# Rotations as two DMAs of every other partition, and moves of squares that alternate between the lower and the upper half of the partitions

### Which function is being tuned?

```python
# x is (1, 2048, 128) float32; 16 heads of 64; everything is float32
qkv = (x @ qkv_w.T).reshape(1, S, 3, H, D)            # q, k, v each (1, H, S, D)
def _rope(t, c, s):
    t1, t2 = t[..., :32], t[..., 32:]
    return concatenate([t1 * c - t2 * s, t1 * s + t2 * c], axis=-1)
q, k = _rope(q, cos, sin), _rope(k, cos, sin)
scores = einsum('bhqd,bhkd->bhqk', q, k) / sqrt(64)
kb = -p * log1p(a * abs(pos_k - pos_q))               # p, a: one number per head
attn = softmax(scores + kb)
x1 = layernorm(x + (attn @ v) @ out_w.T)
out = layernorm(x1 + x1 @ sign(weight).T)
```

### What was edited?

Each rotation is issued as two DMAs in place of four: the rows of `wk` and `wq` are interleaved, so that the two partners of a rotation lie on neighbouring partitions, and one DMA copies the odd partitions of `raw` to the even ones of `rot` and the other the reverse. The interleaved weights come from copies on GpSimd (`pair_up`), which the first projections now wait for, and the tables `sel` and `sel_sin` are laid out to match. The squares of key quarters 1 and 2 exchange their places among the partitions of `pM` (`SPOT`), and the moves of one half of the keys are issued in the order `CROSSING`, in which both the source block and the target block change between partitions 0 to 63 and 64 to 127 from one DMA to the next. `xM` and the mixed buffers of the first and the last unit follow the new order; there the exponential of the second head is done in two instructions, whose sums VectorE adds. In the last unit ScalarE's queue issues the moves of quarters 1 and 3 and SyncE's those of 0 and 2.

```diff
@@ -43,6 +43,9 @@
 RING = 4
 G_BANKS = 3
 
+SPOT = (0, 2, 1, 3)
+CROSSING = ((0, 0), (1, 2), (0, 1), (1, 3), (0, 2), (1, 0), (0, 3), (1, 1))
+
 ROUND = 1.5 * 2.0 ** 23
 ROUND_HI = 1.5 * 2.0 ** 34
 INV_2PI = float(np.float32(1.0 / (2.0 * np.pi)))
@@ -127,6 +130,7 @@
         neg_max = sb("neg_max", [P, 2, 2])
         row_sum = sb("row_sum", [P, RING, 2])
         inv_sum = sb("inv_sum", [P, RING, 2])
+        row_part = sb("row_part", [P, 2, 2])
         freq_c, far_c = sb("freq_c", [P, 1]), sb("far_c", [P, 2])
 
         a_all, p_all, neg_p, inv_p = (sb(n, [P, H]) for n in ("a_all", "p_all", "neg_p", "inv_p"))
@@ -144,6 +148,7 @@
         wv_rows = v_sb[1][:, 0:NPAIR]
 
 
+        wk_land, wq_land = toe[2][:, 0:H * D], toe[2][:, H * D:2 * H * D]
         mixed_first = pM[:, 1, 1].rearrange("p i n q -> p (i n q)")
         mixed_last = raw[(NPAIR - 3) % K_RING][:].rearrange("p a b -> p (a b)")[:, 0:S]
         end = rope_t[:].rearrange("p a b w -> p (a b w)")
@@ -160,7 +165,7 @@
             sem(n) for n in ("angle_in", "p_in", "a_in", "wk0_in", "wq0_in", "xqT_in"))
         xT_in = [sem(f"xT_in{c}") for c in range(4)]
         sel_done, xM_done = sem("sel_done"), sem("xM_done")
-        w1_in = sem("w1_in")
+        w1_in, paired = sem("w1_in"), sem("paired")
         warmed, tables_done, tables_act = (sem(n) for n in ("warmed", "tables_done", "tables_act"))
         wk_in, wv_in, wo_in, ident_in, y_in, fw_in = (
             sem(n) for n in ("wk_in", "wv_in", "wo_in", "ident_in", "y_in", "fw_in"))
@@ -176,7 +181,7 @@
 
         squares, moved = sem("squares"), [[sem(f"moved{b}_{part}") for part in range(2)] for b in range(2)]
         pv_done, o_copied, out_done = sem("pv_done"), sem("o_copied"), sem("out_done")
-        inv_done, y_added = sem("inv_done"), sem("y_added")
+        summed, inv_done, y_added = sem("summed"), sem("inv_done"), sem("y_added")
         stats_done, var_done, std_done = sem("stats_done"), sem("var_done"), sem("std_done")
         sign_done, x1_done, x1_tr, x1T_out = sem("sign_done"), sem("x1_done"), sem("x1_tr"), sem("x1T_out")
         ffn_done, y2_added, y_out = sem("ffn_done"), sem("y2_added"), sem("y_out")
@@ -248,10 +253,8 @@
             wait_for_keys(queue, pair, (0, 1))
 
             queue.wait_ge(k_added, 2 * (pair - 1))
-            for r in range(4):
-                src = r ^ 1
-                queue.dma_start(rot[32 * r:32 * r + 32],
-                                raw[pair % K_RING][32 * src:32 * src + 32]).then_inc(rot_in[0], 16)
+            for x in range(2):
+                queue.dma_start(rot[x::2], raw[pair % K_RING][1 - x::2]).then_inc(rot_in[0], 16)
 
         def rotate_half(queue, pair, half):
             wait_for_keys(queue, pair, (half,))
@@ -259,10 +262,8 @@
                 queue.wait_ge(k_first, half + 1)
             elif pair == 2:
                 queue.wait_ge(k_added, half + 1)
-            for r in range(4):
-                src = r ^ 1
-                queue.dma_start(half_of(rot, half)[32 * r:32 * r + 32],
-                                half_of(raw[pair], half)[32 * src:32 * src + 32]).then_inc(rot_in[half], 16)
+            for x in range(2):
+                queue.dma_start(half_of(rot, half)[x::2], half_of(raw[pair], half)[1 - x::2]).then_inc(rot_in[half], 16)
 
         block = ctx.enter_context(nc.Block())
 
@@ -274,12 +275,12 @@
 
             sp.dma_start(freq_c[:], a["freqs"][:, :]).then_inc(angle_in, 16)
             spread(far_c, "distances", 2, far_in)
-            sp.dma_start(wk[:, 0:P], a["wkT"][:, 0:P]).then_inc(wk0_in, 16)
-            sp.dma_start(wq[:, 0:P], a["wqT"][:, 0:P]).then_inc(wq0_in, 16)
+            sp.dma_start(wk_land[:, 0:P], a["wkT"][:, 0:P]).then_inc(wk0_in, 16)
+            sp.dma_start(wq_land[:, 0:P], a["wqT"][:, 0:P]).then_inc(wq0_in, 16)
             spread(p_all, "bias_p", H, p_in)
             spread(a_all, "bias_a", H, a_in)
-            sp.dma_start(wk[:, P:2 * P], a["wkT"][:, P:2 * P]).then_inc(w1_in, 16)
-            sp.dma_start(wq[:, P:2 * P], a["wqT"][:, P:2 * P]).then_inc(w1_in, 16)
+            sp.dma_start(wk_land[:, P:2 * P], a["wkT"][:, P:2 * P]).then_inc(w1_in, 16)
+            sp.dma_start(wq_land[:, P:2 * P], a["wqT"][:, P:2 * P]).then_inc(w1_in, 16)
             sp.dma_start(ident[:], a["ident"][:, :]).then_inc(ident_in, 16)
 
             def move(u):
@@ -290,25 +291,26 @@
                     sp.wait_ge(pv_done, u - 1)
                 elif u == 1:
                     sp.wait_ge(proj_done, done_at["T", 1, 3])
-                for r in range(4):
-                    if r % 2 == 0:
-                        wait_for_squares(sp, u, r)
-                    for i in range(2 if u == LAST else 4):
-                        if u in TURNED:
-                            sp.dma_start(pM[32 * r:32 * r + 32, u % 2, 0, i].rearrange("p n q -> p (n q)"),
+                for part in range(2):
+                    wait_for_squares(sp, u, 2 * part)
+                    for odd, i in CROSSING:
+                        r = 2 * part + odd
+                        to = 32 * SPOT[r]
+                        if u not in TURNED:
+                            sp.dma_start(pM[to:to + 32, u % 2, :, i].rearrange("p h n q -> p h (n q)"),
+                                         prob_all[32 * i:32 * i + 32, u % 2, :, MV * r:MV * r + MV]
+                                         ).then_inc(moved[u % 2][part], 16)
+                        elif u == 0 or odd == 0:
+                            sp.dma_start(pM[to:to + 32, u % 2, 0, i].rearrange("p n q -> p (n q)"),
                                          prob_all[32 * i:32 * i + 32, u % 2, 0, MV * r:MV * r + MV]
-                                         ).then_inc(moved[u % 2][r // 2], 16)
-                        else:
-                            sp.dma_start(pM[32 * r:32 * r + 32, u % 2, :, i].rearrange("p h n q -> p h (n q)"),
-                                         prob_all[32 * i:32 * i + 32, u % 2, :, MV * r:MV * r + MV]
-                                         ).then_inc(moved[u % 2][r // 2], 16)
+                                         ).then_inc(moved[u % 2][part], 16)
 
             rotate_half(sp, 0, 0)
             for h in range(2):
                 sp.dma_start(wv_rows[D * h:D * h + D], a["wv"][:, h::2, :]).then_inc(wv_in, 16)
             rotate_half(sp, 0, 1)
-            sp.dma_start(wk[:, 2 * P:], a["wkT"][:, 2 * P:]).then_inc(wk_in, 16)
-            sp.dma_start(wq[:, 2 * P:], a["wqT"][:, 2 * P:]).then_inc(wk_in, 16)
+            sp.dma_start(wk_land[:, 2 * P:], a["wkT"][:, 2 * P:]).then_inc(wk_in, 16)
+            sp.dma_start(wq_land[:, 2 * P:], a["wqT"][:, 2 * P:]).then_inc(wk_in, 16)
             rotate_half(sp, 1, 0)
             rotate_half(sp, 1, 1)
             for h in range(2):
@@ -337,29 +339,39 @@
         def _(pool):
             nc.gpsimd.iota(ang[:, 0:W - 1], [[1, W - 1]], 1 - W, 0, allow_small_or_imprecise_dtypes=True).then_inc(counted, 1)
             nc.gpsimd.iota(dist[:], [[1, TOE]], 0, 1, allow_small_or_imprecise_dtypes=True).then_inc(counted, 1)
-            nc.gpsimd.iota(sel[:].rearrange("p (g w) -> p g w", g=4), [[0, 4], [1, 32]], 0, -1,
+            nc.gpsimd.iota(sel[:].rearrange("p (h f x) -> p h f x", h=2, x=2), [[0, 2], [1, 32], [0, 2]], 0, -1,
                            allow_small_or_imprecise_dtypes=True).then_inc(picked, 1)
             pool.wait_ge(picked, 1)
             for c in range(4):
                 rows = slice(32 * c, 32 * c + 32)
                 nc.gpsimd.tensor_scalar(sel[rows, :], sel[rows, :], -32.0 * c, None, ALU.is_equal).then_inc(picked, 1)
             pool.wait_ge(picked, 5)
-            groups = (sel[:].rearrange("p (n g w) -> p n g w", n=2, g=2),
-                      sel_sin[:].rearrange("p (n g w) -> p n g w", n=2, g=2))
-            nc.gpsimd.tensor_scalar(groups[1][:, :, 0], groups[0][:, :, 0], -1.0, None, ALU.mult
-                                    ).then_inc(sel_done, 1)
-            nc.gpsimd.tensor_copy(groups[1][:, :, 1], groups[0][:, :, 1]).then_inc(sel_done, 1)
+
+            def pair_up(first, last, landed, count):
+
+                for to, land, on in ((wk, wk_land, landed[0]), (wq, wq_land, landed[-1])):
+                    pool.wait_ge(on, count)
+                    cut = slice(P * first, P * last)
+                    nc.gpsimd.tensor_copy(to[:, cut].rearrange("p (n f x) -> p n f x", x=2, f=32),
+                                          land[:, cut].rearrange("p (n x f) -> p n f x", x=2, f=32)
+                                          ).then_inc(paired, 1)
+
+            pair_up(0, 1, (wk0_in, wq0_in), 16)
+            nc.gpsimd.tensor_scalar(sel_sin[:, 0::2], sel[:, 0::2], -1.0, None, ALU.mult).then_inc(sel_done, 1)
+            nc.gpsimd.tensor_copy(sel_sin[:, 1::2], sel[:, 1::2]).then_inc(sel_done, 1)
             pool.wait_ge(p_in, 16)
             nc.gpsimd.tensor_scalar(p_all[:], p_all[:], 0.01, None, ALU.max).then_inc(params, 1)
             pool.wait_ge(params, 1)
```

(51 more changed lines are left out.)

### What does the profiler show before the change?

How to read it: one execution, slowest core, us unless ns; L and a number is a source line. 1 busy time by engine, 2 the same in 40 slices (tenths; PEclk the granted TensorE clock), 3 DMA queues, 4 the chain that set the end, 5 groups by cost and what they waited for, 6 DMA issues and landing times. The chain is left out here.

```text
span 254.3 us, 4762 instructions; the slowest of 8 cores (248.6 to 254.3 us)
## 1 busy us (share of the span) xinstructions
PE 227.7 (90%) x1756; PEld 146.0 (57%) x1756; DVE 193.0 (76%) x312; ACT 156.8 (62%) x196; POOL 122.3 (48%) x62
## 2 busy tenths in 40 slices
PE   7896699896999999999999999999997599978982
PEld 3342264372576667565757576666664176738871
DVE  5978487776887786969596969677986588969455
ACT  4489458969468754876397739763966064717031
POOL 8910297447290698059902992099505980000000
PEclk9999679998898989898999988989899688979996
DMA  5569438488889988999799887998898978787700
GB/s 108 137 144 237 106 71 188 104 192 203 202 191 217 215 186 206 223 199 207 163 219 213 184 201 186 227 189 204 204 217 202 207 162 202 181 191 178 179 3 21
DMA packets 26855, 44.94 MB, mean 177 GB/s; under 512 B 5840, under 2 KB 9296, under 8 KB 26192
## 3 DMA queue, kind: packets, MB, share of 16 engines
q1 hardware_dynamic: 25584, 42.90, 74.1%
q10 hardware_dynamic: 1248, 1.74, 2.9%
HBM read 3.59 MB, written 0.13 MB: 15 GB/s over the span
## 5 line engine op out<-in xcount | busy, mean ns | idle before, releaser
L648 DVE CUSTOM_DVE_ANT_0 prob_t<-sc_ps,toe_t 128x1024 f32<-128x1024 f32 x64 | 76.7, 1214 | 39.5 <-PE sc_ps L432 21.2
L878 ACT ACTIVATE prob_t<-prob_t,neg_max_t,neg_p_t 128x2048 f32<-128x2048 f32 x30 | 62.6, 2088 | 47.6 <-DVE neg_max_t L656 47.5
L432 PE MATMUL sc_ps<-raw_t 64*128 64x512 f32 x256 | 73.5, 697 | 13.7 <-DVE neg_max_h_t L648 12.0
L375 POOL TENSOR_TENSOR raw_t<-raw_t,rope_t_t 128x1152 f32<-128x1152 f32 x14 | 36.9, 2633 | 84.5 <-DMA rot_t<-raw_t 84.5
L670 DVE STREAM_TRANSPOSE prob_t<-prob_t 128x1024 f32<-128x1024 f32 (+1 forms) x46 | 70.3, 1554 | 4.4 <-ACT prob_t L878 4.3
L451 PEld LDWEIGHTS o_ps<-pM_t,v_t 128*64 128x64 f32 x1024 | 57.7, 141 | 13.7 <-issue 13.4
L451 PE MATMUL o_ps<-pM_t,v_t 128*64 128x128 f32 x1024 | 61.7, 280 | 1.0 <-DMA pM_t<-prob_t 1.0
L432 PEld LDWEIGHTS sc_ps<-raw_t 64*128 64x128 f32 x256 | 26.0, 209 | 37.3 <-issue 36.3
L396 PEld LDWEIGHTS g_ps<-wv_t,xM_t 128*128 128x128 f32 x256 | 34.6, 209 | 17.4 <-issue 16.3
L396 PE MATMUL g_ps<-wv_t,xM_t 128*128 128x128 f32 x256 | 37.3, 299 | 0.3 <-ACT wv_t L801 0.3
L379 POOL TENSOR_TENSOR raw_t<-raw_t,rot_t 128x1152 f32<-128x1152 f32 x14 | 37.0, 2644 | 1.1
(11 more groups left out here) (94 smaller groups left out, 118.4 us busy)
## 6 DMA issues: line engine op xcount, KB each, us to landing
pM_t<-prob_t SPq DMA_DIRECT2D x224, 128.0 KB, 2.4
rot_t<-raw_t SPq DMA_DIRECT2D x20, 288.0 KB, 4.7
rot_t<-raw_t SPq DMA_DIRECT2D x24, 144.0 KB, 2.5
pM_t<-prob_t SPq DMA_DIRECT2D x24, 64.0 KB, 2.1
xT_t<-xT ACTq DMA_DIRECT2D x4, 256.0 KB, 5.6
v_t<-wv SPq DMA_DIRECT2D x2, 256.0 KB, 4.4
wo_t<-wo SPq DMA_DIRECT2D x2, 256.0 KB, 4.2
pM_t<-prob_t ACTq DMA_DIRECT2D x8, 64.0 KB, 2.0
```

Of the source, the lines that this page charges most:

```text
L375: nc.gpsimd.tensor_tensor(r, r, half_of(cos_t, half), ALU.mult).then_inc(pool_step, 1)
L432: mm = nc.tensor.matmul(sc_ps[:, 2 * h + c], k[rows, qt, HALF:HK], k[rows, half, W * c:W * c + W], start=True, stop=True)
L648: vec.tensor_tensor_reduce(prob[u % 2][h][:, HALF * half:HALF * half + HALF], sc_ps[:, 2 * h:2 * h + 2].rearrange("p a b -> p (a b)"), toe ...
L878: sca.activation(to, scores, ACT.Exp, bias=neg_max[:, u % 2, h:h + 1], scale=neg_p[:, 2 * (u // 2) + h:2 * (u // 2) + h + 1], accum_out=ro ...
```

### What were the times without the change?

| what | before |
|---|---|
| time, median of 2 runs | 256.26 us (255.69 to 256.83) |
| the profiled execution's own time | 256.14 us |
| its span on the slowest core (core 4) | 254.3 us |
| spans of the 8 cores | 248.6 to 254.3 us |
| mean granted TensorE clock of the cores | 0.896 to 0.923 |
| busy: PE / DVE / ACT / POOL | 227.7 / 193.0 / 156.8 / 122.3 us |
| DMA: moved, mean rate | 44.94 MB, 177 GB/s |
| SyncE's queue: packets' time as a share of 16 DMA engines' span | 74.1% |
| moves of 128 KB: count, median from issue to landing | 224, 2.4 us |
| rotation DMAs of 288 KB: count, the same | 20, 4.7 us |
| rotation DMAs of 144 KB: count, the same | 24, 2.5 us |

### Faster or slower?

The edit saved 1.3% of the run time.

| | before | after |
|---|---|---|
| time, median | 256.42 us (10 runs) | 253.06 us (12 runs) |
| ratio, 95% interval | | 0.9871 (0.9833 to 0.9909) |
| profiled execution: its time, its span | 256.14, 254.3 us | 252.77, 251.0 us |
| median span of the cores, die 0 and die 1 | 250.3 and 251.5 us | 249.0 and 248.6 us |
| granted clock of the same | 0.910 and 0.919 | 0.900 and 0.921 |

The kernel is 1.3% faster, about 3.4 us. In some executions the cores of one die were granted a clearly lower clock than those of the other and the kernel took longer; the ratios, and all times in the experiments, leave these out. The page after, slowest core (core 0): busy time of TensorE, packets of SyncE's queue (q1) with their share of the DMA engines' span, and the DMA issues with count, size and microseconds to landing.

What follows compares the result with a forecast made beforehand. TensorE was taken to bound most of the span, the DMA queue close behind; 4.4 us for one stall plus 0.8 for other waits less 0.5 of costs gave 4.7 us, so 251.6 us, between 246.5 and 256.5 us.

Steps and rivals of the forecast that it cites:

- The sum: Whole kernel: 4.4 us for one stall plus 0.8 us for other waits, less 0.5 us of costs, net 4.7 us.
- TensorE bounds the kernel over most of the span, the queue is close behind: Most of the span: TensorE busy 14.00 of 14.00 us and 12.75 of 13.00 us; DMA queue full, sometimes delaying TensorE.
- The gain is the waits for moves: 4.4 us of one stall, 0.8 us of the others: VectorE's waits: stall behind the rotation at 183.98 us, 2.63 + 1.79 us; two others, 1.6 us, come back perhaps by half.
- Neighbouring transfers that touch different halves of the partitions land sooner, by a tenth or more: Moves and rotations: if better overlap follows, they land sooner by an estimated tenth or more, and the waits go.
- Against it 0.5 us for the copies of weights and the split exponentials: Weight copies before the first projection, split exponentials of first and last unit, and an addition: together 0.5 us lost.
- More isn't to be had, since TensorE has no gap left: Full stretches: TensorE has no gap left to give, so no gain beyond the net 4.7 us.
- A fuller TensorE may be granted less clock: TensorE in the full stretches: being busier may lower its granted clock, a limit on the gain; no size given.
- Strided partitions might be slower: Rotations slower, GpSimd copies delay the start, one more stall like that at 197 us: about 261 us; slower: chance 0.06.

Runs made afterwards that it cites:

- the first comparison: The whole change against the kernel before, the runs of the result table: 253.06 us against 256.42 us, ratio 0.9871.

### Why was the prediction right, and where it failed?

The prediction was 251.6 us, 4.7 us less than before, with a range of 246.5 to 256.5 us; measured were 253.06 us, 3.4 us less (ratio 0.9871).

The main cause of what was measured is SyncE's DMA queue. Before the change it issued without a break and passed two units in 26.6 us, of which the rotation of one pair took 3.4 us to issue. The change issues it in 1.2 us. The queue no longer fell behind: it began to wait for VectorE (11.5 us in all on the slowest core, where it had waited 1.4 us), and VectorE stopped waiting for moves (2.1 to 9.1 us on seven cores before, none on any after). With the rotations' part of the change alone the unit fell to 12.04 us and the ratio was 0.9517 (0.9466 to 0.9569); with the moves' part alone the unit stayed over 13 us and the ratio was 0.9873 (0.9795 to 0.9951). That only 3.4 us came of it in the first comparison is due to TensorE's granted clock, as the point on further gains below shows.

The number was met partly by luck. The sum took no account of the clock, and the same change under a higher granted clock gave 241.95 us, 13.7 us less than the kernel before beside it and far below the range.

Point by point:

- **TensorE bounds the kernel over most of the span, the queue is close behind.** Half right. At the granted clock of the first comparison (0.86 to 0.89 on average over units 4 to 11) TensorE needed as much for a unit as the queue, 13.2 to 13.3 us. The two limits lay on top of each other, and a TensorE busy for 14.00 of 14.00 us hid that the queue set the same pace by itself. When the kernel before ran at 0.928 to 0.959 it had idle time on TensorE (21.17 busy of 24 us) and was hardly faster, 255.16 us; and with 0.96 us more of matmuls per unit it was no slower, ratio 0.9994. So the queue was a limit all along, at either clock.
- **The gain is the waits for moves: 4.4 us of one stall, 0.8 us of the others.** Right in place, near in size. 3.4 us were won in units 12 to 15 (39.6 to 36.2 us), where the stall stood; on the slowest cores the wait of 4.56 us became 0.52 us and the eight score matmuls behind it took 1.99 us in place of 3.78 us, which they had taken at a clock of 0.50 after TensorE's idle time. But the stall was no accident of one spot: TensorE projects no more keys there, has less to do (10.35 of 12 us at the full clock), and ran into the queue's limit: the three units took 12.3 to 13.9 us each by core, 13.2 us in the median. Without the queue's limit they take 12.1 us each.
- **Neighbouring transfers that touch different halves of the partitions land sooner, by a tenth or more.** Not so for the moves: 2.3 us to landing against 2.4 us, and with the moves' part of the change alone VectorE still waited 10.9 to 14.9 us per core for them. The rotations landed much sooner, by their spread over alternate partitions.
- **Against it 0.5 us for the copies of weights and the split exponentials.** Too much. In a later pair of runs side by side, the kernel before and the changed one, the first bias instructions came at 23.9 and 24.0 us, those of unit 1 at 35.4 and 35.5 us: the copies cost 0.1 us. From the first bias instruction of unit 15 to the end it was 31.8 and 31.7 us, so the split exponential of the last unit shows no cost either.
- **More isn't to be had, since TensorE has no gap left.** This is the step that failed. It took the granted clock as fixed. In units 4 to 11 the change did win nothing in the first comparison, because TensorE at a mean of 0.88 took the 13.2 us that the queue had taken. In later runs on another chip, where the clock stood at 1.00 throughout these units (0.967 to 0.993 over the whole span) the very same kernel took 241.95 us against 255.6 us, ratio 0.9502, with units of 12.04 us. Slowing TensorE on purpose at that clock, by 0.96 us per unit, made it 7.5 us slower, over half of the 13.7 us, and left a ratio of 0.968. That TensorE's speed decides how much of the change shows is thereby shown. That the clock was what made it slow in the first comparison comes out of the traces: TensorE is busy for 23.48 of 24 us at the full clock, 11.74 us per unit, and 11.74 / 0.88 = 13.3 us (an estimate), where the units took 13.14 to 13.28 us with TensorE busy for 39.65 of 40.00 us. No later run of the changed kernel was granted so low a clock, so this rests on two sets of runs.
- **A fuller TensorE may be granted less clock.** It was not: 0.81 for 62 to 66% of units 4 to 11 after, 61 to 72% before.
- **Strided partitions might be slower.** They were faster: 2.6 us to landing against 4.5 to 4.7 us for 288 KB. The slower kernel of about 261 us, which was to come of it, did not come.

In units 4 to 11 of the first comparison the granted clock had two values, 0.81 and 1.00, on all eight cores, before and after. The Trainium skill, TensorE: Matmul & The Clock Gate, section "Seeing it yourself", tells of a peak-current limiter that takes a die to 13/16 of the clock, 0.81, when its cores run dense matmuls, and holds it there while the load lasts. The level agrees with the trace. The holding does not: the clock went back to 1.00 between stretches at 0.81 with all eight cores at work, and in the later runs of the changed kernel it stood at 1.00 throughout these units. Held at 0.81, a unit of the changed kernel would take up to 12.04 / 0.81 = 14.9 us (an estimate from the rows); it took 13.2 us.

What stays open: how much the alternating moves add once the rotations are cheap (0.9502 with them against 0.9517 without, on two chips, intervals that overlap); why the moves alone won about 1% although the waits stayed, which rests on two executions; and what in the alternate partitions makes the rotations land sooner, since one DMA also touches 64 partitions in place of 32. The longer issue of the old rotations (0.83 against 0.57 us each in the mean) does not come from the form of the DMA: of four alike, the first two took 0.56 and 0.61 us and the last two 0.84 and 1.35 us.

### What carries over to other kernels?

An engine that is busy all the time need not be the only limit: work out what one round costs in each DMA queue that issues in order (here 32 moves and one rotation, 26.6 us for two units), and look at what the queue waits for; a queue that hardly ever waits for its producer may be a limit too. Where two limits coincide, removing one shows only as far as the other allows, so a small measured gain can be a large one under a higher granted clock or after the other engine's work is cut. For copies inside the on-chip memory, lay partners out on alternate partitions, so that one DMA reaches across all 128, rather than in blocks of 32; here a unit took 12.0 to 12.4 us so at the full clock, even with four DMAs for each rotation, in place of 13.3 us.

### What did the runs show of the hardware?

- The same program was granted a mean TensorE clock of 0.897 to 0.928 in one set of runs and 0.967 to 0.993 in another, and took 253.06 and 241.95 us; the kernel before took 256.42 and 255.6 us beside them. In units 4 to 11 the clock was 0.81 for 62 to 66% of the time in the first trace and 1.00 throughout in the second.
- After TensorE had been idle for 4.56 us, eight score matmuls ran at a granted clock of 0.50 (1.2 GHz) and took 3.78 us; the same eight took 1.99 us at 1.00.
- A DMA of 288 KB inside the on-chip memory took 4.5 to 4.7 us from issue to landing between two blocks of 32 partitions and 2.6 us between 64 alternate ones, on a busy queue; one of 576 KB between alternate ones took 3.6 us.
- The time that SyncE's queue needs to issue one DMA was 0.54 to 0.61 us for most, whether of 128, 288 or 576 KB, and up to 1.4 us behind DMAs that landed late. The means were 0.83 us for the rotations by blocks, 0.57 us for those of alternate partitions and 0.68 us for the moves of 128 KB.
